# Four embedding fields selected by 0/1 products instead of gathers, and pair products laid out by TensorE

### Which function is being tuned?

```python
e = jnp.stack([tbl_0[ids[:, 0]], ..., tbl_31[ids[:, 31]]], axis=1)   # [512, 32, 256]
dots = jnp.einsum('bnd,bmd->bnm', e, e)
z = dots[:, iu, ju]                          # i < j: [512, 496]
h = jnp.concatenate([z, dense_ctx], axis=1)  # [512, 512]
h = jnp.maximum(h @ W_top1 + b_top1, 0.0)    # [512, 512]
h = jnp.maximum(h @ W_top2 + b_top2, 0.0)    # [512, 256]
y = h @ W_top3                               # [512, 1]
```

### What was edited?

Fields 1, 2, 4 and 5 (1,000 rows each) are no longer gathered. Their whole tables, padded to 1,024 rows, are loaded (4 MB in eight parts). ScalarE rounds each part to float32r, VectorE subtracts to get the rest; VectorE writes 0/1 matrices (row number equal to id), and TensorE multiplies both parts with them, 512 samples wide: 128 products in all. The other 28 fields are gathered in 112 indirect DMAs of 4 fields x 32 samples into 16 slots of x in place of 32. Transposed rows of all samples stay in SBUF. The squares of pairs are made 32 columns at a time, a predicated copy keeps the wanted half, and TensorE lays it out with 32 products with columns of an identity per 64 samples; one VectorE addition from PSUM then adds the context and writes z. Context weights and the bias of layer 1 move accordingly. The layers run in five pieces (128, 128, 128, 64, 64 samples). W1 and W2 are loaded into the buffers of the table parts once these are used up.

The core of the diff:

```diff
-            gather_tile(0, True)
-            with pool.Fori(1, n_tiles) as t:
-                gather_tile(t, False)
+            for g in range(GATHERS):                      # 112
+                if g >= X_SLOTS:                          # 16
+                    pool.wait_ge(turned, STEP_OF[g - X_SLOTS] + 1)
+                nc.gpsimd.indirect_dma_start(
+                    x[:, g % X_SLOTS, :], None, tables,
+                    bass.IndirectOffsetOnAxis(rows_sb[:, g:g + 1], 0)).then_inc(gathered[g % X_SLOTS], 16)
...
+            def load_part(i):
+                if i >= PART_SLOTS:                       # 3
+                    sp.wait_ge(low_ready, i - PART_SLOTS + 1)
+                t, part = divmod(i, PARTS)
+                sp.dma_start(loads[:, i % PART_SLOTS, :], picked[t, :, part * part_wide:(part + 1) * part_wide]
+                             ).then_inc(part_loaded[i % PART_SLOTS], 16)
...
+            def pick(part):
+                t, half = divmod(part, PARTS)
+                pe.wait_ge(low_ready, part + 1)
+                if half == 0 and t >= 2:
+                    pe.wait_ge(picked_by_act, HALVES * (t - 1))
+                for at in range(PART_CHUNKS):
+                    i = part * PART_CHUNKS + at
+                    pe.wait_ge(hot_ready, i + 1)
+                    for h in range(HALVES):
+                        for split in (high, low):
+                            begin = at * DIM + h * P
+                            last_one = nc.tensor.matmul(
+                                picked_ps[t % 2][h][:, :], split[part % SPLIT_SLOTS][:, begin:begin + P],
+                                hot[i % HOT_SLOTS][:, :],
+                                start=(i % CHUNKS == 0 and split is high),
+                                stop=(i % CHUNKS == CHUNKS - 1 and split is low))
+                    last_one.then_inc(hot_used, 1)
...
+            for part in range(n_parts):                   # 8
+                pick(part)
+                for _ in range(PICKING_STEPS[part]):      # (0, 0, 2, 2, 2, 2, 2, 2)
+                    turn(step)
+                    step += 1
...
-                nc.vector.stream_shuffle(merged[b % 2][:, :, :, :], columns[:, :, :, 0:UPPER],
-                                         rotation).then_inc(shuffled, 1)
...
-                lay_out(nc.vector.tensor_copy, b, in_last, share_dve).then_inc(z_by_dve, 1)
...
+                for s in range(GROUP):
+                    for upper in (True, False):
+                        begin = s * FIELDS + (UPPER if upper else 0)
+                        for q in range(QUARTERS):
+                            first = q * COLS + (UPPER if upper else 0)
+                            last_one = nc.tensor.matmul(
+                                laid_ps[k % 2][q * FIELDS:(q + 1) * FIELDS, s * wide:(s + 1) * wide],
+                                ident[:, begin:begin + FIELDS], columns[:, first:first + COLS, :],
+                                start=upper, stop=not upper)
...
+            def one_hot(i):
+                t, c = divmod(i, CHUNKS)
+                if i >= HOT_SLOTS:
+                    dve.wait_ge(hot_used, i - HOT_SLOTS + 1)
+                nc.vector.tensor_scalar(hot[i % HOT_SLOTS][:, :], picks_sb[:, t, :], row_of_sb[:, c:c + 1], None,
+                                        ALU.is_equal).then_inc(hot_ready, 1)
+            def split_low(part):
+                dve.wait_ge(high_ready, part + 1)
+                nc.vector.tensor_tensor(low[part % SPLIT_SLOTS][:, :], loads[:, part % PART_SLOTS, :],
+                                        high[part % SPLIT_SLOTS][:, :], ALU.subtract).then_inc(low_ready, 1)
...
+                nc.vector.tensor_tensor(to, source, dense_sb[:, k, :, :, :], ALU.add).then_inc(z_ready, 1)
```

More of the change, by code:

```diff
@@ L21, with build @@
 I32 = mybir.dt.int32
+I16 = mybir.dt.int16
+F32R = mybir.dt.float32r
 P = 128
 FIELDS = 32
-PER_GROUP = P // FIELDS
-UPPER = FIELDS // 2
[L27 to L57, removed]
+SAMPLES = 512
+DIM = 256
+HALVES = DIM // P
+PICKED = (1, 2, 4, 5)
+FETCHED = tuple(f for f in range(FIELDS) if f not in PICKED)
+PLACES = FETCHED + PICKED
+N_PICKED = len(PICKED)
+CHUNKS = 8
+PART_CHUNKS = 4
+PARTS = CHUNKS // PART_CHUNKS
+PART_SLOTS = 3
+SPLIT_SLOTS = 2
+HOT_SLOTS = 4
+QUAD = 4
+BLOCK = P // QUAD
+BLOCKS = SAMPLES // BLOCK
+BLOCK_GATHERS = len(FETCHED) // QUAD
+GATHERS = BLOCKS * BLOCK_GATHERS
+X_SLOTS = 16
+STEPS = tuple((g, g + 2) for g in range(0, GATHERS - 2, 2)) + ((GATHERS - 2, GATHERS - 1), (GATHERS - 1, GATHERS))
+STEP_OF = {g: i for i, step in enumerate(STEPS) for g in range(*step)}
+PICKING_STEPS = (0, 0) + (2,) * (N_PICKED * PARTS - 2)
+PICKED_STEPS = sum(PICKING_STEPS)
+GROUP = P // FIELDS
+BLOCK_GROUPS = BLOCK // GROUP
+BANK_BLOCKS = 2
+BANK_GROUPS = BANK_BLOCKS * BLOCK_GROUPS
+BANK_SAMPLES = BANK_GROUPS * GROUP
+BANKS = SAMPLES // BANK_SAMPLES
+UPPER = FIELDS // 2
+QUARTERS = 4
+COLS = UPPER // QUARTERS
+TILE_BANKS = (2, 2, 2, 1, 1)
+TILES = len(TILE_BANKS)
+FIRST_BANK = tuple(sum(TILE_BANKS[:i]) for i in range(TILES))
+TILE = 2 * BANK_SAMPLES
+TILE_OF = tuple(t for t in range(TILES) for _ in range(TILE_BANKS[t]))
+def build(nc, tables, rows, picked, picks, row_of, kept, w1, dense, b1, w2, b2, w3, y):
+    hid1 = w1.shape[1] // COLS
     n1 = hid1 // P
@@ L107, in build @@
[L107 to L112, removed]
+        y_row = sb("y_row", [1, SAMPLES])
+        turned_ps = [ps(f"turned_ps{i}", [P, 4 * P]) for i in range(2)]
+        dots_ps = [ps(f"dots_ps{i}", [P, 4 * P]) for i in range(2)]
+        laid_ps = [ps(f"laid_ps{i}", [P, 4 * P]) for i in range(2)]
@@ L113, in build @@
+        h1_ps = ps("h1_ps", [P, 4 * P])
+        h2_ps = ps("h2_ps", [P, 4 * P])
+        picked_ps = [[dots_ps[0], dots_ps[1]], [h1_ps, h2_ps]]
+        rows_loaded = sem("rows_loaded")
+        picks_loaded = sem("picks_loaded")
+        part_loaded = [sem(f"part_loaded{i}") for i in range(PART_SLOTS)]
+        kept_loaded = sem("kept_loaded")
+        row_of_loaded = sem("row_of_loaded")
+        dense_loaded = sem("dense_loaded")
         weights_loaded = sem("weights_loaded")
-        z_cleared = sem("z_cleared")
@@ new lines, in tile_start, with h1_out, h2_out, y_out @@
+        def tile_start(t):
+            return FIRST_BANK[t] * BANK_SAMPLES
+        def h1_out(t, n):
+            if t == last:
+                return (h1_ps, turned_ps[0], turned_ps[1], dots_ps[BLOCKS % 2])[n][:, 0:tile_samples(t)]
+            return h1_ps[:, n * P:n * P + tile_samples(t)]
+        def h2_out(t, n):
+            if t == last:
+                return (h2_ps, dots_ps[1 - BLOCKS % 2])[n][:, 0:tile_samples(t)]
+            return h2_ps[:, n * P:n * P + tile_samples(t)]
+        def y_out(t):
+            if t == last:
+                return laid_ps[BANKS % 2][0:1, 0:tile_samples(t)]
+            return h2_ps[0:1, n2 * P:n2 * P + tile_samples(t)]
@@ new lines, in _ @@
+            sp.dma_start(row_of_sb[:, :], row_of).then_inc(row_of_loaded, 16)
+            load_part(0)
+            sp.dma_start(picks_sb[:, :, :].rearrange("p t s -> p (t s)"),
+                         picks.to_broadcast([P, N_PICKED * SAMPLES])).then_inc(picks_loaded, 16)
+            for i in range(1, n_parts):
+                load_part(i)
+                if i == 1:
+                    sp.dma_start(kept_sb[:, :], kept).then_inc(kept_loaded, 16)
+            sp.wait_ge(low_ready, n_parts)
@@ L165, in _ @@
             nc.gpsimd.affine_select(out=ident[:, :], in_=ident[:, :], compare_op=ALU.not_equal, fill=1.0,
[L166 to L182, removed]
@@ L188, in _ @@
         @block.tensor
         def _(pe):
[L190 to L229, removed]
-            def last_pair(t):
-                p = TILE_PAIRS - 1
-                pe.wait_ge(gathered[p], (t + 1) * 16)
-                pe.wait_ge(xt_ready, t * TILE_PAIRS + p - 1)
-                turn_group(p, 0, last_xt_ps[0]).then_inc(last_turned, 1)
-                dots(t, p - 1, False)
-                pe.wait_ge(gathered[p + 1], (t + 1) * 16)
-                turn_group(p, 1, last_xt_ps[1]).then_inc(last_turned, 1)
-                for q in range(2):
-                    pe.wait_ge(last_xt_ready, q + 1)
-                    last = group_dots(p, q)
-                last.then_inc(dots_done, 1)
@@ L268, in layer2, with turn @@
-            def layer2(t, first, n):
-                if n == 0:
-                    pe.wait_ge(h1_ready, t + 1)
-                    if not first:
-                        pe.wait_ge(y_ready, t)
-                for c in range(n1):
-                    last = nc.tensor.matmul(h2_ps[:, n, :], w2_sb[:, c, n * P:(n + 1) * P], h1[:, c, :],
-                                            start=(c == 0), stop=(c == n1 - 1))
-                if n == n2 - 1:
-                    last.then_inc(l2_done, 1)
+            def turn(i):
+                if i >= 2:
+                    pe.wait_ge(xt_ready, i - 1)
+                for at, g in enumerate(range(*STEPS[i])):
```

(237 more changed lines are left out.)

328 lines of the change are left out of this document (113 added, 215 removed).

### Where does the old version spend its time?

How to read it: one execution, slowest core, us unless ns; L and a number is a source line. 1 busy time by engine, 2 the same in 40 slices (tenths; PEclk the granted TensorE clock), 3 DMA queues, 4 the chain that set the end, 5 groups by cost and what they waited for, 6 DMA issues and landing times.

```text
span 181.6 us, 4622 instructions
## 1 busy us (share of the span) xinstructions
PE 132.5 (73%) x1636; PEld 106.6 (59%) x1636; DVE 82.0 (45%) x410; ACT 87.6 (48%) x296; POOL 122.2 (67%) x134
## 2 busy tenths in 40 slices
PE   0037868999629867898649658999529666799975
PEld 0035746778517645786527447889307545588775
DVE  1000856005981864007963663007973873204663
ACT  0015758223871957125584856116763954414640
POOL 2777777777777777777777777777777777771000
PEclk9999987999985999999987997899957999657999
DMA  4943433334434333333343333433334334331000
GB/s 117 336 118 97 117 99 105 114 95 116 107 100 116 98 107 112 96 114 108 101 116 95 107 109 93 116 104 98 114 95 113 110 92 117 100 106 58 4 0 4
DMA packets 7063, 18.72 MB, mean 103 GB/s; under 512 B 2532, under 2 KB 2660, under 8 KB 6919
## 3 DMA queue, kind: packets, MB, share of 16 engines
q0 software_dynamic: 6144, 16.79, 32.1%
q1 hardware_dynamic: 902, 1.73, 2.8%
HBM read 18.50 MB, written 0.00 MB: 102 GB/s over the span
## 4 chain that ended last, share of the span: by engine, by line
POOL 32%; PE 29%; issue 15%; DMA 13%; DVE 7%; ACT 2%; POOLq 1%; DVEq 0%; ACTq 0%
POOL x L180 32%; DMA x<-tables,tile_rows 12%; PE xt_ps L206 10%; PE dots_ps L228 8%; PE h_ps L263 7%; DVE z L356 3%; PE h_ps L256 2%; PE dots_ps L320 1%; DMA ids_sb<-ids 1%; DVE merged L428 1%; DVE z_last L356 1%; PE h_ps L282 1%; DVE merged L423 1%; ACT z_last L356 1%; ACT xt L387 1%
## 5 line engine op out<-in xcount | busy, mean ns | idle before, releaser
L180 POOL DMA_INDIRECT x<-tables,tile_rows x128 | 121.5, 949 | 41.2 <-issue 33.5
L206 PE MATMUL xt_ps<-ident,x 128*128 128x128 f32 x256 | 47.8, 316 | 32.9 <-DMA x<-tables,tile_rows 30.2
L387 ACT COPY xt<-xt_ps 128x512 f32<-128x512 f32 x63 | 36.5, 586 | 68.3 <-PE xt_ps L206 67.9
L206 PEld LDWEIGHTS xt_ps<-ident,x 128*128 128x128 f32 x256 | 30.8, 156 | 39.9 <-DMA x<-tables,tile_rows 21.9
L228 PE MATMUL dots_ps<-xt 128*64 128x64 f32 x1024 | 48.8, 245 | 4.3 <-ACT xt L387 3.5
L356 DVE COPY z<-merged 32x16 f32<-32x16 f32 x252 | 49.3, 196 | 4.0
L228 PEld LDWEIGHTS dots_ps<-xt 128*64 128x64 f32 x1024 | 39.7, 153 | 16.5 <-issue 7.8
L356 ACT COPY z<-merged 32x16 f32<-32x16 f32 x196 | 42.2, 215 | 5.1 <-DVE merged L428 2.5
L263 PE MATMUL h_ps<-z,w_sb 128*128 128x128 f32 x128 | 22.9, 312 | 0.7 <-ACT z L356 0.6
L423 DVE LOAD_MASK_SELECT merged<-dots_ps x32 | 0.3, 10 | 48.2 <-PE dots_ps L228 45.2
L263 PEld LDWEIGHTS h_ps<-z,w_sb 128*128 128x128 f32 x128 | 18.8, 214 | 3.0 <-DVE z L356 0.9
(11 more groups left out here) (35 smaller groups left out, 23.0 us busy)
## 6 DMA issues: line engine op xcount, KB each, us to landing
x<-tables,tile_rows POOLq DMA_INDIRECT x128, 2.8
w_sb<-w_slots SPq DMA_DIRECT2D x1, 1024.0 KB
w_sb<-w SPq DMA_DIRECT2D x1, 512.0 KB
ids_sb<-ids SPq DMA_DIRECT2D x1, 64.5 KB, 1.9
dense_sb<-dense SPq DMA_DIRECT2D x1, 38.2 KB
w_dense_sb<-w_dense SPq DMA_DIRECT2D x1, 34.0 KB
upper_sb<-upper SPq DMA_DIRECT2D x1, 8.0 KB, 1.8
b_sb<-b SPq DMA_DIRECT2D x1, 1.0 KB
```

Source lines behind the costliest of these rows:

```text
L180: nc.gpsimd.indirect_dma_start(x[:, k, :], None, tables, bass.IndirectOffsetOnAxis(tile_rows[:, k:k + 1], 0)).then_inc(landed, 16)
L206: last = nc.tensor.transpose(out[:, q, h, :], x[:, 2 * p + q, h * P:(h + 1) * P], ident[:, :])
L387: nc.scalar.copy(xt[:, p % XT_SLOTS, :, :, :], xt_ps[p % 2][:, :, :, :]).then_inc(xt_ready, 1)
```

### How fast was the old version?

| | |
|---|---|
| time, median of 3 runs | 178.05 us (177.95 to 178.08) |
| span of the profiled execution | 181.6 us |
| PE (TensorE matmul) busy | 132.5 us, 73% |
| DVE (VectorE) busy | 82.0 us, 45% |
| ACT (ScalarE) busy | 87.6 us, 48% |
| POOL (GpSimd) busy | 122.2 us, 67% |
| bytes moved by DMA | 18.72 MB |
| chain that ended last, by engine | POOL 32%, PE 29%, issue 15%, DMA 13%, DVE 7% |

### What was expected?

The prediction took GpSimd's gathers, starting 1.25 to 1.26 us apart, as the bound. It summed 178.05 - 20.1 (gathers) - 1.5 (end) + 2 (stalls) = 158.4 us, range 153.5 to 166.

### Did it help?

The edit saved 2.8% of the run time.

The changed kernel takes 172.9 us (median; 171.82 to 173.56) against 178.0 us: 0.972 of the time before, with a 95% interval of 0.968 to 0.977. It is faster, by 5.1 us and not by the 19.6 us forecast. The traced run took 173.6 us.

The account below looks back on a forecast made before the run.

Parts of the forecast that it names:

- 16 gathers fewer, 20.1 us: GpSimd's gather path: removing 16 of 128 gathers, each 1.254 us from start to start, saves 20.1 us.
- The 4.9 us: GpSimd's gather stretch in the kernel before, 3.9 to 164 us: only 4.9 us goes to waits for a free slot.
- 2 us of stalls while the fields are picked: GpSimd with 16 slots waits for first transposes at about 24 us, behind three rounds of products; 2 us allowed.
- The price of a product: TensorE's 512-column float32r products: 0.21 us each at a column per cycle, 27 us for 128, mostly in the first 45 us.
- 1 to 2 us less behind the last gather: After the last gather, where the old kernel needs 17.4 us: TensorE should be less behind, so 1 to 2 us off.
- about the same: Layout behind the last gather: small copies (1.7 us) become 32 short matmuls and one addition of about the same length.
- The rival, a product as dear per column as an f32 transpose: TensorE products cost 0.75 us each, 96 us in all, GpSimd stands still; about 195 us; chance of slower overall 0.06.

### Why was the prediction wrong?

The direction was right, and the size was not: forecast were 158.4 us (153.5 to 166), and measured 172.9 us. The main cause of the gain is the 16 gathers left out: the last gather starts at 151.4 us instead of 163.2. The main causes of its smallness are TensorE's work on the picked fields, which holds the gathers back (the last one starts 9.0 us late), and a longer way from the last gather to the end (19.4 us, where about 12.0 were left before).

- **16 gathers fewer, 20.1 us.** Right. Outside the first 45 us gathers still take 949 ns and start 1.25 us apart. The first starts 0.7 us earlier (3.21 instead of 3.93 us), which was not in the sum. The 4.9 us that the prediction read as waits for a slot in the kernel before are 16 gaps of the usual 0.30 us: that kernel never waited longer.
- **2 us of stalls while the fields are picked.** This step failed: the delay measured 9.0 us. The 2 us were an allowance without a row behind it. The price of a product was nearly right (16 of them take 3.66 us, 0.23 us each, for 0.21 assumed), but the first ten start 0.43 us apart, 2 us more in all. And the first product waits until 12.24 us for the ids, whose 512 KB land 7.1 us after their issue; the products with twelve steps of transposes (two gathers each) then fill TensorE to 49.3 us without a break, and the squares of pairs that had piled up follow with 7.0 us of stops (3.77, 1.37 and 1.86 us). The transpose that frees the slot of x for the gather at 70.0 us comes 2.5 us late. Beside that, gathers are stretched next to VectorE's work on the parts, up to 1.98 us each and 5.6 us in all. With the subtractions replaced by fills the kernel took 172.4 us, no change that can be seen: the gathers waited for TensorE instead. With half the products left out, no gather waited for a slot and the last one started 5.5 us earlier, though TensorE still stopped for 7.1 us; with half the products and the subtractions left out it started 7.0 us earlier, and the kernel took 168.9 us.
- **1 to 2 us less behind the last gather.** This step failed too, and cost the most. It started from a trace 5.4 us longer than the run of the median: TensorE was late near the end there, with half its clock for 10 us, and 17.4 us lay behind the last gather. A run of 178.05 us spans 176.2 us, which leaves about 12.0 us, and the chain of that kernel with TensorE not late adds up to 11.7 us. TensorE's lateness, which the prediction hoped to reduce, was thus hardly in the median run, and the new kernel has it: 19.4 us in all, 7.4 us more, not 1.5 less. TensorE transposes the last rows 3.8 us after they landed, as squares of pairs and layers of another piece come first (with four equal pieces the last transposes came 2.3 us earlier). 2.5 us more are the last layers, since 128-column weights with 64 samples take as long as with 128; with the weights split in halves the kernel took 169.3 us, and that stretch 2.3 us less. The last squares, 32 columns at a time, take 1.30 us in place of 0.73. About 0.7 us is layout: 1.98 us of products and 0.42 us of addition in place of 1.66 us of copies, where "about the same" was forecast. Together that is 7.6 us, read from two traces.
- **The sum again.** 7.0 us more of stalls, 8.9 us more at the end and 0.7 us less at the start are 15.2 us; the traced run took 0.7 us more than the median, so 14.5 us, which is the miss. The 8.9 us rest on the 12.0 us, which no trace of a 178 us run shows directly.
- **The rival, a product as dear per column as an f32 transpose (195 us).** It did not happen; 0.23 us is under a third of the 0.75 us it needed.

Left open: no run took TensorE's stops away, so what they add to the late slot beside the products is not shown. With half the products and the subtractions left out the end grew by 2.5 us, of which the trace shows 1.0 us ahead of the last transposes and 1.0 us as a stop; no run parts them.

### What carries over to other kernels?

When work is moved off the engine that paces a kernel, look at when the receiving engine does it, not only at its busy share: TensorE had 27% of the span free, but the products stood in front of the transposes that free the gather's slots. Check that the span you read a tail from agrees with the timed median, and look at the granted clock there, before you subtract from it. What lies behind the last gather counts in full, so keep other pieces' layers out of it, and try narrower weights there: halves of 64 columns took 2.3 us less here, with twice the instructions.

### What did the runs show of the hardware?

- TensorE stopped seven times, 13.1 us in all, with nothing to wait for that the profile shows, inside long rows of short matmuls: a block of squares is 256 instructions in 1.3 us. The instruction queue moved 0.41 MB in 25 packets of 16 KB, and each of the seven stops ended 1.2 to 1.6 us after such a packet had landed (the stop that ended at 56.02 us after a packet from 53.6 to 54.8 us); the other 18 packets were not followed by such a stop. The kernel before had 10 packets and 2.7 us of such idle time ahead of transposes. The Trainium skill (Runtime: NRT & Kernel Launch, Instruction fetch mechanics) says that instructions come in blocks of 16 KiB and that the cost of crossing one is mostly hidden. The size agrees with the packets; if the stops are that cost, it was not hidden here, where instructions took about 5 ns each. No run tested it alone.
- In each of the three longest stops (3.8, 2.1 and 2.2 us, from 52.3, 93.9 and 123.9 us) the granted clock fell to half, the lower of its two levels (1.2 of 2.4 GHz; at 54.4, 95.3 and 126.0 us), and it rose again at 61.2, 102.2 and 129.5 us, when TensorE had work again. So a stop cost more than itself: twelve instructions of the transposes took 2.90 us at 57.6 us, where eight took 0.87 us while the fields were picked.
- The first ten products, after 12 us in which TensorE did nothing, started 0.43 us apart (12.24 to 16.64 us), the later ones 0.23 us. The page's row of the clock shows full speed in both stretches; the spacing of the instructions shows the difference.
- GpSimd's gathers took longer beside VectorE's work on SBUF: 1.93 us beside a subtraction of 1.22 us. The Trainium skill (GPSIMD Engine Reference, Key points) says that GpSimd shares its SBUF interfaces with VectorE, with contention for instructions with two SBUF inputs or in a two-port mode; the trace agrees for the subtraction. With fills in place of the subtractions a gather took 966 ns on average instead of 999, still 17 ns more than before; no run took VectorE's comparisons away.
